# Image scores released from their values, weight splits moved later, a shorter inverse root, and the residual added on another engine

**Profile.** One profiled execution on the slowest core, in us unless ns is written; L12 is line 12 of the kernel. 1 busy time (PEld: TensorE's weight loads), 2 busy tenths in 40 slices (PEclk: granted clock), 3 DMA queues, 4 the chain that ended last, 5 costly groups with the idle time before them and its releaser, 6 DMA issues.

```text
span 794.2 us, 18966 instructions
## 1 busy us (share of the span) xinstructions
PE 629.2 (79%) x5168; PEld 560.9 (71%) x5168; DVE 559.1 (70%) x2247; ACT 316.7 (40%) x790; POOL 466.9 (59%) x700
## 2 busy tenths in 40 slices
PE   3729879669787887977773789999999999999550
PEld 2617758549576675847573789999899999997440
DVE  1674375836759395857564668888788878888997
ACT  0204433242444443333311335666566666652000
POOL 7783999937074553717476773776676767760000
PEclk8767998877899899999875699999999999999555
DMA  5400010044233343213237674665666666658884
GB/s 172 117 7 22 1 54 2 4 140 164 88 129 121 118 146 113 106 53 116 79 119 217 234 244 111 191 191 178 183 192 191 192 178 198 194 181 246 287 278 148
DMA packets 71278, 113.28 MB, mean 143 GB/s; under 512 B 12208, under 2 KB 55128, under 8 KB 70904
## 3 DMA queue, kind: packets, MB, share of 16 engines
q1 hardware_dynamic: 48842, 67.60, 28.9%
q0 software_dynamic: 16768, 40.72, 14.6%
q10 hardware_dynamic: 5568, 3.76, 1.5%
HBM read 61.78 MB, written 51.65 MB: 143 GB/s over the span
## 4 chain that ended last, share of the span: by engine, by line
PE 50%; DVE 19%; POOL 10%; issue 7%; DMA 6%; SPq 5%; ACT 2%; DVEq 0%; ACTq 0%; POOLq 0%
PE bank L1372 11%; DMA xr<-xs 3%; DVE yt L1345 3%; PE bank L1482 3%; SPq L676 2%; PE bank L1613 2%; PE bank L1611 2%; PE bank L1607 2%; PE bank L1483 2%; PE bank L1608 2%; PE bank L1609 2%; PE bank L1631 2%; PE bank L1630 2%; DVE ot L1346 2%; DVE ot L1347 2%
## 5 line engine op out<-in xcount | busy, mean ns | idle before, releaser
L777 POOL DMA_INDIRECT xs<-rowbuf,slot_i x160 | 157.0, 981 | 141.5 <-DVE slot_i L1242 94.4
L801 POOL DMA_INDIRECT ytok<-ysb,yidx x168 | 161.6, 962 | 72.4 <-issue 46.3
L1304 DVE TENSOR_TENSOR hl_l<-bank,hl_h 128x256 fp32r<-128x256 f32 x208 | 77.5, 415 | 21.9 <-ACT hl_h L812 19.5
L812 ACT CAST hl_h<-bank 128x512 fp32r<-128x512 f32 x104 | 61.0, 587 | 45.8 <-PE bank L1372 39.9
L1372 PE MATMUL bank<-ident,xr 128*128 128x128 f32 x416 | 65.3, 282 | 10.2 <-DMA xr<-xs 6.5
L1607 PE MATMUL bank<-wx,hl_h 128*128 (+1 forms) x208 | 68.1, 327 | 0.0
L941 ACT ACTIVATE glu<-bank 128x256 f32<-128x256 f32 x104 | 40.1, 386 | 68.3 <-PE bank L1613 65.9
L1629 PE MATMUL bank<-wx,a_h 128*128 (+1 forms) x208 | 63.9, 307 | 0.5 <-DVE h L1324 0.5
L1310 DVE TENSOR_TENSOR act_t<-bank,glu 128x256 f32<-128x256 f32 x104 | 44.2, 425 | 26.3 <-ACT glu L941 24.9
L1611 PE MATMUL bank<-wx,hl_l 128*128 (+1 forms) x208 | 58.8, 283 | 3.5 <-DVE hl_l L1304 3.5
L1613 PE MATMUL bank<-wb,hl_l 66*128 (+1 forms) x208 | 59.7, 287 | 0.0
(11 more groups left out here) (383 smaller groups left out, 1815.0 us busy)
## 6 DMA issues: line engine op xcount, KB each, us to landing
xr<-xs SPq DMA_DIRECT2D x168, 144.0 KB
yt<-ytok SPq DMA_DIRECT2D x32, 384.0 KB
xd<-rowbuf SPq DMA_DIRECT2D x8, 640.0 KB, 3.4
xr<-xd SPq DMA_DIRECT2D x20, 256.0 KB
patch_sb<-in_patches_dram SPq DMA_DIRECT2D x8, 384.0 KB, 3.7
out_dram<-ot ACTq DMA_DIRECT2D x32, 96.0 KB
ytok<-ysb,yidx POOLq DMA_INDIRECT x168
xs<-rowbuf,slot_i POOLq DMA_INDIRECT x160
```

What stands on the lines that cost most here:

```text
L777: pool.indirect_dma_start(out=xs[turn // GT], in_=rowbuf[turn % 2][:, t, :], in_offset=None, out_offset=bass.IndirectOffsetOnAxis(ap=slot_ ...
L801: pool.indirect_dma_start(out=ytok, in_=ysb[:, n % SLOTS_Y, j, :], in_offset=None, out_offset=bass.IndirectOffsetOnAxis(ap=yidx[:, n % SLO ...
L1304: v.tensor_tensor(hl_l[rows, q % 2, cols], XT[q % 2][rows, cols], hl_h[rows, q % 2, cols].bitcast(F32), ALU.subtract)\
```

**Old kernel.**

- time, median of 3: 800.28 us
- profiled execution, its own time: 796.07 us
- its span: 794.2 us
- PE busy: 629.2 us (79%)
- DVE busy: 559.1 us (70%)
- POOL busy: 466.9 us (59%)
- ACT busy: 316.7 us (40%)
- chain that ended last: PE 50%, DVE 19%, POOL 10%, issue 7%, DMA 6%

**Computes.**

```python
h = tok(x)                      # conv 16x16, 12-head attention over 25 patches, projection
h = concat([h, txt(x_txt)], 1)  # table gather, 6-qubit circuit per token, projection to 192
h = h + attn(layernorm(h))      # one attention over 153 rows
xt = layernorm(h)
scores = softmax(xt @ gate_w + gate_b)
idx = top 4 of (scores + bias), from the best 4 of 8 groups
y = sum over idx of 2.5 * scores * ((silu(xt @ Wu + bu) * (xt @ Wg + bg)) @ Wd + bd)
y = y + (silu(xt @ sWu + sbu) * (xt @ sWg + sbg)) @ sWd + sbd
out = h + y
```

**Modification.** Four things change. The image scores (step 2) no longer wait for `v_ready`, the copies of the values by VectorE; the transposes of step 4 wait for it, ahead of the product that reads the values. The 16 weight splits move three positions on: the first is at step 8 of turn 3 and the last at step 6 of turn 7, where they were at step 1 of turn 3 to step 8 of turn 6. The inverse root of the layer norms uses another start and two unequal refinements instead of three equal ones: eleven small VectorE instructions in place of thirteen, of which nine are waited for instead of twelve. In the last loop POOL adds `h2` to one of the four gathered rows as they land, and VectorE waits for POOL and drops its own addition.

```diff
-        WEIGHT_STEPS = {("image", k, t): 4 * (t - 3) + j for t in range(3, 7) for j, k in enumerate((1, 3, 6, 8))}
+        WEIGHT_STEPS = {("image", k, t): 4 * (t - 3) + j - 3 for t in range(3, TURNS) for j, k in enumerate((1, 3, 6, 8))
+                        if 0 <= 4 * (t - 3) + j - 3 < len(staged)}
...
+            pool.wait_ge(S["y0_ready"], NPAIR)
+            pool.wait_ge(S["y1_ready"], NPAIR)
+            for k in range(TURNS * TILES):
+                pool.wait_ge(S[f"yt_in{k % SLOTS_T}"], 16 * TILE_LOADS[k])
+                last = yt[:, k % SLOTS_T, TOPK - 1, :]
+                pool.tensor_tensor(last, last, h2[:, k, :], ALU.add).then_inc(S["h2_added"], 1)
...
             def ln_finish(stat, done):
...
-                own.link(v.tensor_scalar(vare[:, :], mv[:, :, 1], EPS, None, ALU.add))
-                own.mark(v.tensor_scalar(nhalf[:, :], vare[:, :], -0.5, None, ALU.mult))
-                root = rstd[:, :].bitcast(I32)
-                own.link(v.tensor_scalar(root, vare[:, :].bitcast(I32), 1, None, ALU.logical_shift_right))
-                own.link(v.tensor_scalar(root, root, -1.0, RSQRT_MAGIC, ALU.mult, ALU.add))
-                for _ in range(3):
-                    own.link(v.tensor_tensor(nt[:, :], rstd[:, :], rstd[:, :], ALU.mult))
-                    own.link(v.tensor_tensor(nt[:, :], nt[:, :], nhalf[:, :], ALU.mult))
-                    own.link(v.scalar_tensor_tensor(out=rstd[:, :], in0=nt[:, :], scalar=1.5, in1=rstd[:, :], op0=ALU.add, op1=ALU.mult))
+                own.mark(v.tensor_scalar(vare[:, :], mv[:, :, 1], EPS, None, ALU.add))
+                own.mark(v.tensor_scalar(nhalf[:, :], mv[:, :, 1], EPS, -ROOT_B, ALU.add, ALU.mult))
+                own.link(v.tensor_scalar(vscale[:, :], mv[:, :, 1], EPS, ROOT_SCALE ** -2, ALU.add, ALU.mult))
+                own.link(v.tensor_scalar(rstd[:, :].bitcast(I32), vare[:, :].bitcast(I32), -0.5, RSQRT_MAGIC, ALU.mult, ALU.add))
+                own.link(v.tensor_tensor(nt[:, :], rstd[:, :], rstd[:, :], ALU.mult))
+                own.link(v.tensor_tensor(nt[:, :], nt[:, :], nhalf[:, :], ALU.mult))
+                own.link(v.scalar_tensor_tensor(out=rstd[:, :], in0=nt[:, :], scalar=ROOT_A, in1=rstd[:, :], op0=ALU.add, op1=ALU.mult))
+                own.link(v.tensor_tensor(nt[:, :], rstd[:, :], rstd[:, :], ALU.mult))
+                own.link(v.tensor_tensor(nt[:, :], nt[:, :], vscale[:, :], ALU.mult))
+                own.link(v.scalar_tensor_tensor(out=nt[:, :], in0=nt[:, :], scalar=-10.0 / 3.0, in1=nt[:, :], op0=ALU.add, op1=ALU.mult))
+                own.link(v.scalar_tensor_tensor(out=rstd[:, :], in0=nt[:, :], scalar=5.0, in1=rstd[:, :], op0=ALU.add, op1=ALU.mult))
...
             def add_up(k):
-                dve.wait_ge(S[f"yt_in{k % SLOTS_T}"], 16 * TILE_LOADS[k])
+                dve.wait_ge(S["h2_added"], k + 1)
...
                 own.link(v.tensor_tensor(o, rows[:, 0, :], rows[:, 1, :], ALU.add))
-                own.link(v.tensor_tensor(o, o, h2[:, k, :], ALU.add))
...
                 if s == 2:
                     pe.wait_ge(S["qT_ready"], turn + 1)
-                    pe.wait_ge(S["v_ready"], 4 * turn + 4)
                     pe.wait_ge(S["kdiag_ready"], 4 * turn + 4)
...
                 if s == 4:
+                    pe.wait_ge(S["v_ready"], 4 * turn + 4)
                     pe.wait_ge(S["iprob_exp"], turn + 1)
```

More of the change, by code:

```diff
@@ L53 @@
 EPS = 1e-5
-RSQRT_MAGIC = float(0x5f3759df)
+RSQRT_MAGIC = float(0x5f1ffff9)
+ROOT_SCALE = 0.375
+ROOT_B = 0.703952253 * ROOT_SCALE
+ROOT_A = 2.38924456 * ROOT_B
 C1, S1, CP1, SP1, C2, S2, CP2, SP2, C3, S3 = [NQ * i for i in range(10)]
@@ L225, in early_fusion @@
         ln = [{n: sb1(f"{n}{i}", [P, TILES, w] if w else [P, TILES])
-               for n, w in (("stats", 6), ("mv", 2), ("vare", 0), ("nhalf", 0), ("rstd", 0), ("nt", 0), ("nmr", 0))} for i in range(2)]
+               for n, w in (("stats", 6), ("mv", 2), ("vare", 0), ("nhalf", 0), ("vscale", 0), ("rstd", 0), ("nt", 0), ("nmr", 0))} for i in range(2)]
         xn = sb1("xn", [P, TILES, D + 1])
@@ L311, in early_fusion @@
             xr_in0 xr_in1 xr_in2 xr_in3 xr_in4 xr_in5 xr_in6 xr_in7 xt_done high_ready low_ready lowB_ready ug_done sl_ready act_ready at_done ah_ready al_ready dn_done y0_ready y1_ready
-            yidx_ready y_out0 y_out1 y_out2 y_out3 yt_clear yt_in0 yt_in1 yt_in2 yt_in3 yt_in4 yt_in5 yt_in6 yt_in7 sum_ready
+            yidx_ready y_out0 y_out1 y_out2 y_out3 yt_clear yt_in0 yt_in1 yt_in2 yt_in3 yt_in4 yt_in5 yt_in6 yt_in7 h2_added sum_ready
             out_stored0 out_stored1 out_stored2 out_stored3 out_stored4 out_stored5 out_stored6 out_stored7""".split()
@@ L1014, in ln_finish @@
                 carry_wait()
-                mv, vare, nhalf, rstd, nt = (stat[k] for k in ("mv", "vare", "nhalf", "rstd", "nt"))
+                mv, vare, nhalf, vscale, rstd, nt = (stat[k] for k in ("mv", "vare", "nhalf", "vscale", "rstd", "nt"))
                 for t in range(TILES):
```

**Forecast.** The prediction took two stretches as bound by waits and the last sums by VectorE alone, with the expert products unchanged. It summed 800.3 - 12 - 10 - 2 - 2 = 774 us, 8 times in 10 within 762 to 787.

**Outcome.** The kernel now needs 3.8% less time.

The changed kernel took 771.02 us (median of 4 runs, 766.09 to 773.36) against 798.88 us for the kernel before (median of 4 runs, 796.8 to 808.19; one run more than in the table of the time before): a ratio of 0.9621 (95% interval 0.9531 to 0.9712). The profiled execution took 771.91 us, with a span of 770.1 us against 794.2 us.

What follows compares the result with a forecast made beforehand.

Steps and rivals of the forecast that it cites:

- 12 us from the scores: Turns 4 to 7: score matmuls idle 3.3 us each, 13.3 us in all, waiting for value copies; nearly all returns, 12 us.
- 10 us from the weight split in turn 3: Turn 3: ScalarE waits 9.8 us for the split's load; moved to step 8, it finds the load landed, about 10 us.
- 2 us from the roots: Layer norms in the turns: the shorter root takes some 0.45 us less, once per turn on the chain, 2 us.
- 2 us from the last sums: Last sums, 40 tiles: VectorE drops one addition, but POOL's addition mostly excludes VectorE's; 1.55 to 1.85 us per tile, 2 us.
- The three terms for the turns: Turns: 12 us from early scores, 10 us from the moved weight split, 2 us from the shorter roots.
- the gain kept: Turn 7 and expert products: turn 7 shares the scores' 12 us gain; the products, TensorE nearly full, stay as they are.
- additions of POOL and VectorE in SBUF exclude each other: Last sums: both seem to exclude each other when reading SBUF; only the bank-reading addition (354 ns) may hide POOL's 0.57 us.
- 14 us of dropped additions: Last sums: dropping one VectorE addition of 358 ns per tile, 13.9 us in all, looks like 14 us.
- a full overlap would make 762 us: Last sums: if POOL's and VectorE's additions overlap fully, the whole kernel takes 762 us instead of 774.

**Why the prediction was right, and where its terms were not.**

The prediction was 774 us, and 771.02 us were measured, inside its range of 762 to 787. Its sum was 12 us from the scores, 10 us from the weight split in turn 3, 2 us from the roots and 2 us from the last sums. The total held; the terms did not all. The three terms for the turns add up to 24 us and the stretches of the turns gained 24.2 us in the profiles (18.2, 8.1 and -2.1), but from other parts than counted.

**The main cause** is that two waits are gone together, and the larger part shows ahead of turn 4. Before, ScalarE stood 9.8 us in turn 3 at the first weight split, whose load could start only after the circuit of the later texts, and TensorE's next products waited for copies behind it; and in each turn from turn 2 on the score matmuls stood idle for 3.3 to 4.9 us until the values were copied. After, turn 4 begins at 183.5 us instead of 201.7: 18.2 of the 24.1 us by which the two profiled spans differ. It takes both: with the splits alone put back at turn 3 the kernel took 0.9886 of the time before instead of 0.9621, and turn 4 began at 201.4 us again; with the wait of the scores alone put back it took 0.9946, and turn 4 began at 191.6 us. With both put back nothing of the gain was left (1.0114). Some 4 of the 18.2 us go with the clock: from 16 us to turn 4 TensorE was busy for 139.1 us before and 135.4 us after, at a mean granted clock of 0.81 and 0.84.

**The term for the split, 10 us, was about right, and what the prediction left out is the scores ahead of turn 4.** With the scores still waiting, the later splits alone let turn 4 begin 10.1 us earlier than before (191.6 against 201.7 us). The prediction counted the scores in turns 4 to 7 only and put their idle time in turns 2 and 3 (3.5 and 4.9 us in the profile before) at nothing. Released as well, they moved turn 4 on to 183.5 us, 8.1 us more. These are single profiles: two more with the same code up to there have turn 4 at 183.2 and 191.3 us, the later one at a granted clock of 0.82 up to that point; the two compared here both stood at 0.85.

The wait at the split ends at a fixed event, the load after the circuit: in the four profiles with early splits the first one begins at 159.5 to 160.9 us. So whatever else comes earlier only lengthens it: with the scores released and the roots shortened but the splits early, ScalarE waited 15.9 us and TensorE 16.3 us. All four profiles with early splits have turn 4 begin at 200.4 to 201.7 us, the six with late ones at 183.2 to 191.6 us.

**The scores were right in mechanism, and their term of 12 us for turns 4 to 7 was too large.** The idle time of 3.3 us a turn is gone. With the wait put back alone, turns 4 to 6 took 131.0 us against 125.6 at nearly the same granted clock (0.91 and 0.90): 5.4 us where the prediction counted some 9 for three of its four turns, and turn 7 to the first product took 3.3 us more. A part of what was released goes into the next waits: TensorE's waits for the scatter slots in the whole stretch of turns rose from 19.7 us to 23.0. Over the whole kernel the released scores were worth more than 12 us: with that wait put back the kernel took 0.9946 of the time before, some 26 us more than the changed kernel, and 8.1 us of it lie ahead of turn 4. A part goes with TensorE's clock, as five runs with the wait put back had a mean of 0.847 to 0.851 and the changed kernel's runs 0.865 to 0.869.

**Turn 7 and the products took 4.3 us more** (2.1 and 2.2) in the two profiles, where the prediction saw the gain kept. That the change did this is not shown. Two more profiles with the changed kernel's code up to the sums took 104.4 and 106.8 us from turn 7 to the first product and 289.3 and 286.6 us for the products, against 106.8 and 286.7 in the changed kernel. From the first projection of turn 7 for some 40 us, the granted clock was 0.83 instead of 0.95. Whether the splits moved into turn 7 cost anything is not shown either: with the splits early again this stretch took 106.2 us, but at a clock of 0.72 against 0.76. Why the products took 284 to 291 us in the ten profiles of this case, with the same code, was not tried.

**The last sums were right in size and half right in reason.** Predicted were 2 us; in the five profiles with the residual on POOL the sums took 65.6 to 68.2 us and in the four with it on VectorE (the kernel before among them) 69.3 to 69.6, 2.2 us apart in the mean. The prediction's reason was that additions of POOL and VectorE in SBUF exclude each other. That shows: VectorE's additions in SBUF grew from 551 to 623 ns and from 358 to 491 ns, and the one that reads the bank stayed at 353. The Trainium skill, "SBUF — State Buffer", section "SBUF: two separate sides", says that a VectorE operation with two SBUF inputs and a GpSimd operation that reads SBUF take a shared pair of ports by an exclusive lock. The trace agrees with the direction; the mean stretch of 72 and 133 ns is well below a whole POOL addition of 652 ns. But it is not what limited the gain. With the residual added by neither engine, VectorE's additions were back at 554 and 358 ns and the sums still took 66.3 us, with the 16 DMA engines 97% busy at 298 GB/s in their first half and loads of gathered rows as 51.7% of the chain. Of the 14 us of dropped additions all but some 3 us (69.6 to 66.3) would have been lost to the DMA in any case. The step that failed is the claim that a full overlap would make 762 us: the DMA with its loads and stores was close behind VectorE already, and the DMA's share in the old profile was not set against VectorE's pace.

**The roots' term (2 us) was right for the work and wrong for the effect.** A root takes some 0.54 us less (at its shortest 2.49 against 1.95 us from the start of its first instruction to the start of the last). With the old roots alone put back the kernel took 0.9763 of the time before instead of 0.9621, 11 us more, though the two intervals (0.9648 to 0.9877 and 0.9531 to 0.9712) still overlap; with the shorter roots alone the kernel before took 1.0126 (1.0043 to 1.0208), 10 us more as well. Turns 4 to 6 show where: the same 1018 matmuls are busy for 110.89 us at a mean granted clock of 0.90 in the changed kernel and 119.99 us at 0.84 with the old roots, 110.19 us at 0.91 in the kernel before and 124.21 us at 0.81 with the shorter ones. So the total of 28 us is the sum of waits removed and of a clock that happened to be as high after the change as before it, which the prediction did not foresee: there its total was lucky. With the two waits removed, but the old roots and sums, the clock in turns 4 to 6 was 0.82 and the ratio 0.9822, half of the gain.

**What to carry to other kernels.**

A wait that ends at a fixed event can be worth more than its length in the profile: everything that arrives earlier is swallowed by it until it is removed (here 10 us alone, and 18 us together with another wait ahead of it), so remove it first. A wait that comes back every turn is to be counted in every turn, also in those ahead of the stretch that is looked at. Before an engine is relieved, set the next limit (here the DMA's share, 0.88 in the first half of the sums) against its pace, for it may be only a few per cent behind. And where parts of a change don't add, compare the granted clock and the busy time of the same matmuls stretch by stretch before the parts are credited with times, and see first how far two profiles of one code lie apart.

**What the runs showed of the hardware.**

TensorE's clock decides some 10 us here. It is granted at 1.2 GHz in short stretches within the turns and at 2.4 GHz between them, and roots shorter by half a microsecond went with a change in how often. The same code does not always get the same clock either: three profiles that share their code up to the sums had a mean of 0.90, 0.89 and 0.85 in turns 4 to 6. In turn 4 of the changed kernel the half clock was granted twice for 3.4 us (the stretch from 197.0, and that from 207.3; columns as above):

```profile
197.00:200.40 3.40, 3.40 (x15) 3.40 (x16) 0.00 (x0) 1.42 (x4) 2.65 (x3) 0.50 0.28 106
200.40:207.30 6.90, 5.91 (x79) 5.14 (x77) 2.92 (x10) 2.81 (x13) 5.18 (x6) 0.99 0.50 165
207.30:210.70 3.40, 3.40 (x18) 3.06 (x18) 1.63 (x7) 1.45 (x5) 2.68 (x3) 0.50 0.38 146
```

With the old roots it was granted once, for 20.5 us in the same turn:

```profile
188.00:198.60 10.60, 8.28 (x124) 4.96 (x122) 9.56 (x43) 6.14 (x13) 0.00 (x0) 1.00 0.24 76
198.60:219.10 20.50, 19.02 (x113) 17.23 (x114) 6.65 (x34) 7.12 (x23) 14.79 (x16) 0.50 0.39 144
```

In both, the clock first fell within 1 us of the end of a wait of TensorE for the scatter slots, of 2.7 to 2.8 us in this turn. In the changed kernel that holds for each of turns 4 to 7, where such a wait (2.2 to 2.8 us) ended at 197.0, 237.5, 279.4 and 322.4 us and the half clock began at 197.0, 238.0, 278.9 and 323.3 us. With the old roots TensorE had also waited 0.6 us for a copy that it did not wait for in the changed kernel. The Trainium skill, "TensorE: Matmul & The Clock Gate", section "HAM oscillation — how this bites in real kernels", describes a clock that falls again and again where TensorE idles between bursts. The trace agrees with that, as these times show. Why the clock stayed down for 3.4 us in one profile and 20.5 us in the other is not shown by these runs and stays open.
